# A four-layer graph network: target rows split inside the message pass, attention tables stored under the split, node marks from small tables

### What does this kernel compute?

```python
# L1: one message per edge, averaged over the edges of a target
x = jnp.concatenate([h[src], h[dst], edge_attr], axis=-1)
x = jax.nn.gelu(x @ mW1 + mb1)
x = jax.nn.gelu(x @ mW2 + mb2)
agg = jax.ops.segment_sum(x @ mW3 + mb3, dst, num_segments=h.shape[0]) / (count + 1e-08)
...
# L2, twice: attention with a softmax over the edges of a target
xl = (h @ Wl + bl).reshape(N, H, HD)
xr = (h @ Wr + br).reshape(N, H, HD)
score = jnp.einsum('ehd,hd->eh', jax.nn.leaky_relu(xl[src] + xr[dst], NEG), att)
m = jax.ops.segment_max(score, dst, num_segments=N)
ex = jnp.exp(score - m[dst])
out = jax.ops.segment_sum(ex / den[dst] * xl[src], dst, num_segments=N)
```

### Which lines change?

The split and the clearing move from a phase of their own into VectorE's part of the message pass, and TensorE waits for the split before its first use. For GATv2 the store of the table goes into the phase of the split, where SyncE starts it after the fourth VectorE step. In `mask_tables` GpSimd makes only small tables; ScalarE spreads them over `c.sel`, and VectorE multiplies the digit marks in, ahead of its digit work.

```diff
-def mlp_pass(nc, c, table, recs, w1, b1, w2, b2, hots, hotts):
+def mlp_pass(nc, c, table, target_rows, recs, w1, b1, w2, b2, hots, hotts):
...
                             mg, mk = RING * i + r, r % 2
+                            if isinstance(i, int) and mg == 0:
+                                pe.wait_ge(mine_cut, 4)
                             pe.wait_ge(hott_ready, mg + 1)
...
                 @block.vector
                 def _(ve):
+                    cut = chained(ve, mine_cut)
+                    cut_rows(ve, cut, c, target_rows)
+                    cut(ve.memset(c.acc[:, :, :], 0.0))
                     for k in range(2):
                         ve.memset(g2[k][:, :, D:D + 1], 1.0).then_inc(ones_set, 1)
                     ve.wait_ge(w_in, 64)
...
+        quarter = sb("quarter", [P, TG])
+        here = [sb(f"here{k}", [P, TG, values]) for k, (_, _, _, values) in enumerate(DIGITS)]
+        once = sb("once", [64, SC])
...
-                    sel = c.sel[:, :, :]
-                    count(g.memset(sel, -BIG))
-                    count(g.affine_select(out=sel, in_=sel, compare_op=ALU.is_ge, fill=0.0, base=-64,
-                                          pattern=[[-DIG, TG], [0, HEADS * BN]], channel_multiplier=1))
-                    count(g.affine_select(out=sel, in_=sel, compare_op=ALU.is_ge, fill=0.0, base=64 + DIG - 1,
-                                          pattern=[[DIG, TG], [0, HEADS * BN]], channel_multiplier=-1))
-                    for at, shift, _, values in DIGITS:
-                        inner = 1 << shift
-                        for q in range(TG):
-                            part = c.sel[:, q * HEADS:(q + 1) * HEADS, :].rearrange("p h (a n i) -> p (h a) n i", n=values, i=inner)
-                            ins = g.affine_select(out=part, in_=part, compare_op=ALU.not_equal, fill=0.0, base=-64 - q * DIG - at,
-                                                  pattern=[[0, HEADS * BN // (values * inner)], [-1, values], [0, inner]],
-                                                  channel_multiplier=1)
-                        count(ins)
-                    for m in range(PARTS):
-                        count(g.affine_select(out=sel, in_=sel, compare_op=ALU.not_equal, fill=1.0, base=-m * CUT,
-                                              pattern=[[-1, SC], [0, BN]], channel_multiplier=1))
+                    count(g.memset(quarter[:, :], -BIG))
+                    count(g.affine_select(out=quarter[:, :], in_=quarter[:, :], compare_op=ALU.is_ge, fill=0.0, base=-64,
+                                          pattern=[[-DIG, TG]], channel_multiplier=1))
+                    count(g.affine_select(out=quarter[:, :], in_=quarter[:, :], compare_op=ALU.is_ge, fill=0.0, base=64 + DIG - 1,
+                                          pattern=[[DIG, TG]], channel_multiplier=-1))
+                    for k, (at, _, _, values) in enumerate(DIGITS):
+                        g.memset(here[k][:, :, :], 1.0).then_inc(sel_set, 1)
+                        g.wait_ge(sel_set, 4 + 2 * k)
+                        g.affine_select(out=here[k][:, :, :], in_=here[k][:, :, :], compare_op=ALU.not_equal, fill=0.0, base=-64 - at,
+                                        pattern=[[-DIG, TG], [-1, values]], channel_multiplier=1).then_inc(sel_set, 1)
+
+                @block.scalar
+                def _(act):
+                    act.wait_ge(sel_set, 3)
+                    act.activation(c.sel[64:P, :, :].rearrange("p (q h) n -> p q (h n)", q=TG),
+                                   quarter[64:P, :].unsqueeze(2).to_broadcast([64, TG, HEADS * BN]), ACT.Copy).then_inc(laid, 1)
+                    act.wait_ge(v, 2)
+                    act.activation(c.sel[0:64, :, :], once[:, :].unsqueeze(2).to_broadcast([64, SC, BN]), ACT.Copy).then_inc(laid, 1)
...
                     ve.tensor_copy(blk[:, :], c.gblk[:, :]).then_inc(blk_ready, 1)
+                    step(ve.tensor_tensor(once[:, :], c.ident[0:64, 0:SC], c.ident[0:64, CUT:CUT + SC], ALU.add))
+                    step(ve.tensor_tensor(once[:, :], once[:, :], c.ident[0:64, 2 * CUT:2 * CUT + SC], ALU.add))
+                    ve.wait_ge(laid, 1)
+                    ve.wait_ge(sel_set, 9)
+                    for k, (_, shift, _, values) in enumerate(DIGITS):
+                        inner = 1 << shift
+                        for q in range(TG):
+                            part = c.sel[64:P, q * HEADS:(q + 1) * HEADS, :].rearrange("p h (a n i) -> p (h a) n i", n=values, i=inner)
+                            ins = ve.tensor_tensor(part, part, here[k][64:P, q, :].unsqueeze(1).unsqueeze(3)
+                                                   .to_broadcast([64, HEADS * BN // (values * inner), values, inner]), ALU.mult)
+                        step(ins)
                     step(ve.tensor_copy(low[:, :, :], c.dlo[:, :, :]))
...
-            def before(ve, step):
-                cut_rows(ve, step, c, rows2[:, :, D:2 * D])
-                step(ve.memset(c.acc[:, :, :], 0.0))
-            vector_steps(nc, before)
-            mlp_pass(nc, c, src_tab, recs[0:SLOTS, :], ...)
+            mlp_pass(nc, c, src_tab, rows2[:, :, D:2 * D], recs[0:SLOTS, :], ...)
...
-                    def before(ve, step):
...
-                    vector_steps(nc, before)
-                    load_rows(nc, [(head_tab.rearrange("(b p) f -> p b f", p=BN), rows2[:, :, D:D + TW])])
+                    with phase(nc, "v", "stored") as (v, stored):
+                        with nc.Block() as block:
+                            @block.vector
+                            def _(ve):
+                                step = chained(ve, v)
...
+                                cut_rows(ve, step, c, rows2[:, :, 0:D])
+                                step(ve.memset(c.acc[:, :, :], 0.0))
+
+                            @block.sync
+                            def _(sp):
+                                sp.wait_ge(v, 4)
+                                sp.dma_start(head_tab.rearrange("(b p) f -> p b f", p=BN), rows2[:, :, D:D + TW]).then_inc(stored, 16)
+                                sp.wait_ge(stored, 16)
```

More of the change, by code:

```diff
@@ L1326, in mlp_pass @@
         rv = recs.rearrange("(g k p) f -> p g k f", p=P, k=TG)
-        with phase(nc, "idx_ready", "in0", "in1", "in2", "in3", "in4", "in5", "in6", "in7", "feat0", "feat1", "feat2", "feat3", "feat4", "feat5", "feat6", "feat7", "w_in", "ones_set",
+        with phase(nc, "idx_ready", "in0", "in1", "in2", "in3", "in4", "in5", "in6", "in7", "feat0", "feat1", "feat2", "feat3", "feat4", "feat5", "feat6", "feat7", "w_in", "ones_set", "mine_cut",
                    "hot_ready", "tgt_ready", "dist_ready", "hott_ready", "featt_ready", "featt_out",
@@ L1330, in mlp_pass @@
                    "hst0", "hst1", "hst2", "hst3", "hst4", "hst5", "hst6", "hst7", "tst0", "tst1", "tst2", "tst3") as \
-                (idx_ready, in0, in1, in2, in3, in4, in5, in6, in7, feat0, feat1, feat2, feat3, feat4, feat5, feat6, feat7, w_in, ones_set,
+                (idx_ready, in0, in1, in2, in3, in4, in5, in6, in7, feat0, feat1, feat2, feat3, feat4, feat5, feat6, feat7, w_in, ones_set, mine_cut,
                  hot_ready, tgt_ready, dist_ready, hott_ready, featt_ready, featt_out,
@@ L1524, in mask_tables @@
         ps = pb("ps_blk", [P, 512])
-        with phase(nc, "v", "consts", "sel_set", "blk_ready", "told", "even") as (v, consts, sel_set, blk_ready, told, even):
+        with phase(nc, "v", "consts", "sel_set", "blk_ready", "told", "laid") as (v, consts, sel_set, blk_ready, told, laid):
             with nc.Block() as block:
@@ L1989, in gnn_kernel @@
             linear(nc, c, [(c.h, w[:, 0:2, :].rearrange("p a f -> p (a f)"))], 2 * D, rows2, table=src_tab, table_cols=D)
-            def before(ve, step):
-                cut_rows(ve, step, c, rows2[:, :, D:2 * D])
-                step(ve.memset(c.acc[:, :, :], 0.0))
-            vector_steps(nc, before)
-            mlp_pass(nc, c, src_tab, recs[0:SLOTS, :], a["L1_gnn_mW1"], a["L1_gnn_mb1"], a["L1_gnn_mW2"], a["L1_gnn_mb2"], hots, hotts)
+            mlp_pass(nc, c, src_tab, rows2[:, :, D:2 * D], recs[0:SLOTS, :], a["L1_gnn_mW1"], a["L1_gnn_mb1"], a["L1_gnn_mW2"], a["L1_gnn_mb2"], hots, hotts)
             def mean(ve, step):
@@ L2046, in gnn_kernel @@
                     linear(nc, c, [(c.h, w[:, :])], 2 * D, rows2, addend=lambda b: brow[:, :, :].rearrange("p a f -> p (a f)"))
-                    def before(ve, step):
[L2049 to L2055, removed]
-                    vector_steps(nc, before)
-                    load_rows(nc, [(head_tab.rearrange("(b p) f -> p b f", p=BN), rows2[:, :, D:D + TW])])
+                    with phase(nc, "v", "stored") as (v, stored):
[3 more added lines that the diff above has]
+                                step = chained(ve, v)
+                                linear_part = rows2[:, :, 2 * D + HEADS:D + TW]
```

(6 more changed lines are left out.)

### What does the profiler show before the change?

The page is one execution under the profiler, slowest core; times in us unless marked ns, Lnnn a source line. Parts: engine busy times, 40 slices in busy tenths (PEclk is TensorE's granted clock), DMA queues, the critical chain, the costliest instruction groups (busy, mean ns, idle before and its releaser), DMA issues. The chain is left out here.

```text
span 7649.4 us, 153993 instructions
## 1 busy us (share of the span) xinstructions
PE 5096.2 (67%) x44603; PEld 4257.1 (56%) x44935; DVE 5085.8 (66%) x12349; ACT 2753.5 (36%) x6113; POOL 3662.1 (48%) x3623
## 2 busy tenths in 40 slices
PE   2111117666667768599999745888885688888477
PEld 1010102555557767466666534777774577777377
DVE  8454552999866768544444355888886789888521
ACT  1000000478765647355555431333332233333200
POOL 2777771234300000077777615777772577777100
PEclk9999999888889989899999967999997899999688
DMA  4111114134332424155555702455555344546355
GB/s 182 52 53 52 53 51 162 63 114 134 118 130 96 148 86 160 51 153 154 157 153 155 118 18 82 130 133 132 129 132 50 110 131 133 131 131 123 57 197 214
DMA packets 662769, 884.50 MB, mean 116 GB/s; under 512 B 304425, under 2 KB 487254, under 8 KB 643668
## 3 DMA queue, kind: packets, MB, share of 16 engines
q1 hardware_dynamic: 553028, 674.48, 27.0%
q0 software_dynamic: 109568, 207.74, 14.0%
HBM read 648.77 MB, written 233.08 MB: 115 GB/s over the span
## 5 line engine op out<-in xcount | busy, mean ns | idle before, releaser
L989 POOL DMA_INDIRECT rows<-head_table,idxb x1760 | 1707.7, 970 | 801.9 <-issue 476.5
L989 POOL DMA_INDIRECT rows<-source_table,idxb x880 | 851.6, 968 | 1424.5 <-ACT idxb L1009 1156.5
L1702 DVE TENSOR_REDUCE gtop<-ps_top 128x1 f32<-128x512 f32 x1760 | 1204.0, 684 | 70.9 <-PE ps_top L1839 64.1
L363 POOL DMA_INDIRECT records<-recb,idxb x784 | 760.7, 970 | 257.2 <-issue 247.0
L787 PE MATMUL ps_cells<-hot 128*128 128x128 bf16 x4608 | 476.5, 247 | 261.1 <-DVE hot L745 114.8
L391 PE MATMUL ps_g<-hott 64*128 64x128 bf16 x784 | 59.6, 304 | 841.6 <-ACT hott L405 834.2
L1096 PE MATMUL ps_acc<-rows,pt 128*128 128x128 f32 x3750 | 515.4, 279 | 136.0 <-DVE pt L1117 120.6
L1839 PE MATMUL ps_top<-srow,sel 128*128 128x128 bf16 x7040 | 581.2, 230 | 9.6 <-DVE gtop L1702 3.9
L1096 PEld LDWEIGHTS ps_acc<-rows,pt 128*128 128x128 f32 x3750 | 460.4, 192 | 170.1 <-DVE pt L1117 162.3
L1851 PE MATMUL ps_acc<-val,hot 128*128 128x132 f32 x3520 | 542.7, 302 | 9.8 <-DVE val L1665 8.6
L787 PEld LDWEIGHTS ps_cells<-hot 128*128 128x128 bf16 x4608 | 352.7, 111 | 304.8 <-issue 286.1
(11 more groups left out here) (327 smaller groups left out, 12167.9 us busy)
## 6 DMA issues: line engine op xcount, KB each, us to landing
logs<-log_counts SPq DMA_DIRECT2D x75, 1600.0 KB
hot<-one_hots SPq DMA_DIRECT2D x440, 256.0 KB
wt<-edge_weights SPq DMA_DIRECT2D x50, 1600.0 KB
one_hots<-hot SPq DMA_DIRECT2D x220, 256.0 KB, 2.5
hott<-one_hots_t SPq DMA_DIRECT2D x440, 128.0 KB
edge_weights<-both SPq DMA_DIRECT2D x125, 320.0 KB, 2.8
log_counts<-none SPq DMA_DIRECT2D x125, 320.0 KB, 2.2
records<-blank SPq DMA_DIRECT2D x16, 1870.0 KB
```

What stands on the lines that cost most here:

```text
L363: g.indirect_dma_start(out=recs[:, :], out_offset=bass.IndirectOffsetOnAxis(ap=idxb[k][:, t:t + 1], axis=0), in_=recb[k][:, t, :], in_offs ...
L989: g.indirect_dma_start(out=rows[r][:, k, :], out_offset=None, in_=table, in_offset=bass.IndirectOffsetOnAxis(ap=idxb[r][:, k:k + 1], axis= ...
L1702: ve.tensor_reduce(gtop[:, h:h + 1], ps_top[h % TOPS][:, :], AX.X, ALU.max).then_inc(topped, 1)
```

### How fast was the old version?

| what | value |
|---|---|
| time, median of 3 | 7642.79 us (7638.81 to 7650.15) |
| time of the profiled execution | 7651.11 us |
| its span in the trace | 7649.4 us |
| TensorE busy | 5096.2 us (67%) |
| VectorE busy | 5085.8 us (66%) |
| GpSimd busy | 3662.1 us (48%) |
| ScalarE busy | 2753.5 us (36%) |

### Did it help?

Change in run time: -0.61%.

The changed kernel took 7596.18 us (median of 6 runs, 7588.10 to 7606.94), the kernel before 7643.82 us in the same comparison (6 runs, 7638.81 to 7650.15): 47.6 us less, a ratio of 0.9939 with a 95% interval of 0.9926 to 0.9951. In a second comparison it took 7593.16 us against 7649.78 us, ratio 0.9929 (0.9916 to 0.9943). The profiled execution took 7606.94 us, with a span of 7605.2 us against 7649.4 us before.

A forecast was written before the change was run, and what follows sets the result against it. The prediction counted in full four stretches where one engine works while the others stand at a barrier: 14 us (mask stage) + 18.7 (GATv2 preparation) + 8 (message pass) = 41 us, so 7602 us, between 7587 and 7619.

The forecast's parts named there:

- The table's store: GATv2 preparation: stored from the fourth step, it lands under 15 us of VectorE work; 10.4 us first layer, 18.7 us together.
- The mask stage: Node marks: GpSimd's 54.2 us becomes 45 us, with 5 us more off the VectorE chain; gain 14 us, 9 to 18 plausible.
- the small tables and the first ScalarE copy: Mask stage, ahead of the products: tiny tables and a ScalarE copy of 2,048 columns, about 4.5 us.
- the twelve products: Mask stage, after the ScalarE copy: twelve products of 512 columns, 8.3 us, before the old VectorE chain.
- the 5 us by which the old VectorE chain should shrink: Mask stage: the 32.5 us VectorE chain loses 5 us, as 220 columns took 4.42 us beside a busy GpSimd.
- The message pass: Start of the message pass: loads under the split and earlier gathers together taken as 8 us.
- weights that load under the split: Message pass, before the first one-hot: weights loaded under the cut cost nothing there, 6.4 us.
- gathers that start 17 us earlier: Message pass: first groups wait for rows, so the earlier start gives a little beyond 6.4 us, 8 us taken in all.
- The feared way to a slower end: Message pass: gathers collide with stores and loads, 220 steps stretch 0.4 us each, 88 us, about 7690 us; slower: chance 0.03.

### Why was the prediction right in its direction and where its sum missed?

The forecast was 7602 us, 41 us off; measured were 7596.2 us, 47.6 us off. The main cause of the gain lies in stretches where one engine or one transfer held up all others between barriers. In the stage that makes the node marks, GpSimd's 54 us of marking became small tables, two ScalarE copies and 7.58 us of VectorE products, 22.8 us less. The store of the two attention tables went under VectorE's work, 18.6 us less. In the message pass, loads and gathers went under the split, 8.4 us less. These are the numbers of the traces. Each part put alone into the kernel before gained too: 21.8, 15.5 and 13.7 us of 7665.8 us.

**The table's store: right.** The forecast said that the store, begun after VectorE's fourth step, lands under the remaining 15 us of VectorE work, for 10.4 us in the first layer and 8.3 us in the second. The traces show 10.2 and 8.4 us. VectorE's idle time ahead of the pass fell from 11.34 to 1.14 us and from 9.30 to 0.92 us.

**The mask stage: right in kind, and the term that was too small.** The forecast took 14 us, with 9 to 18 us as plausible, where 22.8 us were measured. Two of its terms were a little high: the small tables and the first ScalarE copy took 2.7 us and not 4.5, the twelve products 7.58 us and not 8.3. The term that failed was the 5 us by which the old VectorE chain should shrink with GpSimd quiet. It shrank by 11.5 us, from 32.5 to 21.05 us. The forecast took one slow row as the sign, a scaling of 220 columns at 4.42 us beside a busy GpSimd, and guessed the rest; most rows were held up. Six of the seven casts and shifts of 880 columns took 1.0 to 2.2 us beside GpSimd and 0.62 us without it; the products, 4.2 and 8.2 us against 3.8 and 7.5 us, lost little. That GpSimd is the cause was shown by a run of the old kernel in which VectorE waited until the marks were done: its chain took 21.06 us, and GpSimd's twelve strided selections took 25.26 us in place of 41.19. Each engine held the other up, and side by side they saved 4.5 us over one after the other (55.2 against 59.6 us; one trace of the latter). So the new stage gains twice: GpSimd's long work is gone, and with it what it cost VectorE.

The Trainium skill, page "SBUF — State Buffer", section "Who interferes with whom", says that VectorE and GpSimd share a pair of SBUF ports, that a VectorE scaling by a constant is among the kinds that can use this pair too, and that the instruction issued first then keeps the pair to its end while the other one waits in full. The trace agrees: a GpSimd selection ran from 4584.72 to 4589.26 us, and the 220-column scaling, begun at 4584.96, ended at 4589.38 us, 4.42 us where 0.28 us is its own.

**The message pass: its size met by luck, and the gathers' term too small.** The forecast had 6.4 us from weights that load under the split, and 1.6 us more from gathers that start 17 us earlier, since the first groups wait for rows: 8 us in all. The pass was 8.4 us shorter in the pair of traces, but that agreement is luck. GpSimd issues its 880 gathers one after the other, 1.27 us apart, and they set the pace of the whole pass: in all eight traces VectorE adds the 200th of the 220 groups to its sums 15.4 to 16.9 us after that group's first gather. Counted from the split's start, this addition came after 1050.0 to 1053.0 us in four traces without the split's move and after 1037.0 to 1038.1 us in three with it, 12 to 16 us earlier. What follows took 145.9 to 157.0 us in all of them, and happened to take 6.5 us longer in the first trace of the changed kernel than in that of the kernel before. In another comparison, with the split's move alone put into the kernel before, the pass was 13.6 us shorter and the time 13.7 us. With the gathers held back until the split was done, and all else as in the changed kernel, the 200th addition came 5.8 us later (1043.0 against 1037.2 us, one trace each), though TensorE's and VectorE's first rows came just as early. So 11 of the 17 us by which the gathers start earlier were worth 5.8 us up to there, where the forecast had 1.6 us for all of them. How the rest divides between the loads and the 6 us by which the held gathers still start earlier than in the kernel before, no run separates.

The feared way to a slower end, gathers running ahead into the pass's own stores, does not show: between 3300 and 4100 us GpSimd issued 158 gathers in nearly every 200 us, before and after alike.

The range of 7587 to 7619 us held the time. The miss in the mask stage, 8.8 us, went past what was called plausible for that stage, but it is inside the range of the whole.

### What carries over to other kernels?

Where VectorE and GpSimd work side by side on SBUF, as in the node marks here, their rows can be no measure of what either costs alone: compare a row with the same form elsewhere in the trace, and when the work of one goes away, take the whole chain of the other at its undisturbed rates. A phase in which one engine works and the rest stand at a barrier is the place for the next phase's loads and the last one's stores. In a pass that is fed by a queue of gathers at a fixed pace, compare traces at a late group ahead of the end as well as at the end: here traces of one kind agreed within 3 us at the 200th of 220 groups and differed by up to 10.5 us at the end, so that only the former showed what an earlier start of the queue is worth.

### What did the runs show of the hardware that was not expected?

- Two engines that look busy at the same time can be taking turns: making the node marks on GpSimd and the digits of the node numbers on VectorE took 55.2 us side by side and 59.6 us one after the other, with 37.7 us and 21.06 us of undisturbed work.
- With the gathers started under the split, one gather's issue takes 3.27 to 3.48 us in three traces, where the others take 0.94 to 1.46 us; it falls on the last subtraction of the split, and ends when the clearing starts. With the gathers held until the split is done, the longest issue is 1.46 us. In all eight traces each issue above 1.05 us (49 to 53 of 880) overlaps a VectorE operation on two tensors in SBUF, while over 140 others beside such an operation stay below that. What makes the difference was not tried.
- The length of the message pass differs between traces of the same code by more than the parts of this change are worth: without the change 1201.8 us in one trace and 1206.9 to 1207.4 us in three others, with it 1183.0 us in one and 1193.4 us in another. Nearly all of that arises in the last 20 of its 220 groups.
- There a packet of the gathers, in the kernel before, goes from about 0.18 to 0.80 us of a DMA engine's time, and the engines are full while they move half as much. The step comes with the 208th group of edges in all eight traces, the first that holds no edge and whose slots all name one source row. Whether that is the reason was not tried.
